# A two-stage sandwich kernel: where row maxima, key loads and query loads stand in the first attention, and where the last norms stand

## The chip, the cores and the metric

The program runs on one core of one Trainium2 chip. The metric is the time of one execution in microseconds on the device. TensorE (PE in the rows) does matmuls and transposes, VectorE (DVE) reduces and combines, ScalarE (ACT) copies and applies functions, GpSimd (POOL) does small element-wise work, and SyncE (SP) issues all DMAs of this program on one queue. The engines run their own instruction streams in order and wait for each other through semaphores.

## The reference

The input is x, 2048 rows of 128 channels.

```python
x = x + _layernorm(_L0_attn_ref(_layernorm(x), w_attn, w_proj))
x = x + _layernorm(_L0_ffn_ref(_layernorm(x), Wqkv, q_scale, k_scale, Wo, ...))
```

The first part is causal attention with 16 heads of 8 channels over all 2048 rows: `softmax(q k^T / sqrt(8)) v`, then a projection. The second part is six layers; each has a windowed attention (16 heads of 64, windows of 32 rows, one window of look-back) and a gated feed-forward, both with a residual. The last line adds the norm of the second part's result to x.

## The kernel before, in words

**First attention.** The 2048 rows are four chunks of 512 rows; with four heads at a time (a quad) that makes 16 blocks. Block b covers the queries of chunk b // 4 and the heads of quad b % 4. Each block needs the maximum of every score row before its exponentials, and the kernel gets it from a pass of its own:

- A *unit* is 128 queries of one head against one chunk of keys: TensorE multiplies them into one of three score banks (`scores_qk`, line 586; the mask is added at line 589 on the diagonal chunk), and VectorE reduces the bank to one column of `mpart` (`maxima`, line 453). A unit is 512 keys wide, on the diagonal chunk 128, 256, 384 or 512. Blocks 0 to 3 have 16 units each, blocks 4 to 7 have 32, and so on to 64.
- When a block's units are done, VectorE joins them (`row_max`), TensorE turns the 128x16 result (`turn_max`, line 596), ScalarE negates and copies it (`copy_max`), GpSimd splits it into three bf16 parts (`split_max`), and SyncE writes these as three more rows of the block's queries (`place_max`, line 355). With them the score matmul itself subtracts the maximum.
- The block's own work is a loop over steps of 128 keys (4, 8, 12 or 16 steps): four score matmuls (`scores_kq`, line 607), two exponentials on ScalarE (line 524), four value matmuls (`values`, line 625).

Units and `turn_max` of later blocks stand between the matmuls of earlier blocks' steps, in the order that `lay_out` writes down before the program is built: a small planner that keeps TensorE's clock in cycles (`now`) and VectorE's (`reader`), and has rules for when a unit is `due`, `held` or `free` and when a turn may be put. The first `FIRST` units come ahead of the loop.

The queries lie in four slots (`q_rows`), so block b + 4 can be loaded when block b's score matmuls are done. Queries and keys are first split into bf16 parts, stored to DRAM and read back (`store_queries`, `store_keys`, `load_queries`, `load_keys`); one `load_keys(c)` is three DMAs of 384 KB, one `load_queries(b)` three of 96 KB. All of these and `place_max` stand in one written order on SyncE's queue:

```python
store_queries(3)
store_keys(3)
load_keys(1)
place_max(0)
place_max(1)
load_keys(2)
load_keys(3)
for b in range(BLOCKS):
    if 1 <= b and b + 1 < BLOCKS:
        place_max(b + 1)
    if b + QSLOTS < BLOCKS:
        load_queries(b + QSLOTS)
```

**Six layers.** These run as a software pipeline over chunks of four 128-row tiles, each chunk in four slots (k = 0 to 3) written out per engine; tiles of several ages share a slot. The last two chunks only drain: in them the feed-forward of the layer's last two chunks of rows is finished. `add_ffn` (line 1176) writes the layer's output Y of one 512-row chunk, at k = 3.

**Last norm.** After the layers the block of engine programs ends, semaphores are cleared, and a new one begins: 16 transposes of Y into four fresh banks (line 1545), then for each 512-row chunk statistics on VectorE (lines 130 to 137), a power on GpSimd (line 143), the normalised rows (line 149), the residual (line 1559), and a store by SyncE.

## Time and profile before

| | us |
|---|---|
| median of 3 runs | 2288.2 |
| lowest and highest run | 2286.68, 2292.41 |
| profiled execution, its own time | 2297.92 |
| span of its instructions | 2294.1 |
| first attention in the span, to its last exponential | 0 to 535.1 |
| six layers, to the last write of Y | about 600 to 2275.95 |
| last norm, to the end of the span | 2275.95 to 2294.1 |

The profiled execution is 9.7 us above the median of the runs; the span leaves 3.8 us of its time outside. Times inside the span count from its first instruction. A granted clock of 1.00 is 2.4 GHz on TensorE, 0.50 is 1.2 GHz.

### The profile page before, as it was taken

The page shows a single profiled execution, that of the slowest core. Times are in us where ns is not written, and L with a number is a line of the kernel's source. Part 1 is how long each engine was busy: PE and PEld are TensorE (multiplying, and loading weights), DVE is VectorE, ACT ScalarE, POOL GpSimd, SP SyncE. Part 2 cuts the span into 40 slices and gives each one's busy share as a digit, 9 for nine tenths or more (in the row PEclk, how much of TensorE's full clock was granted, in tenths as well). Part 3 has the DMA queues.
Part 4 walks back from the last instruction along what each step waited for, and adds up shares of the span by engine and source line. Part 5 has one row for each costly group of instructions (what it writes and reads, how often), then busy time and mean ns, then how long its engine had stood idle before and what let it go on. Part 6 is the DMA issues. An engine that isn't in the chain of part 4 may idle for free. (4 is left out here: it accounts for less than half of the span.)

```text
span 2294.1 us, 54326 instructions
## 1 busy us (share of the span) xinstructions
PE 2142.2 (93%) x21396; PEld 1312.6 (57%) x21396; DVE 1943.0 (85%) x2696; ACT 1773.8 (77%) x2166; POOL 1152.2 (50%) x507
## 2 busy tenths in 40 slices
PE   5899999996699999999999999999999999999994
PEld 2333333323276666666666666666666666766662
DVE  6588899904599999989998999989999899999983
ACT  2345556694488899899898899889999899899872
POOL 1000000002476676766766766756766666767640
PEclk7689999998799999999999999999999999999998
DMA  5200000003011111111211111111111111211110
GB/s 144 54 16 12 12 6 12 1 1 90 10 44 33 29 57 47 48 29 29 65 39 39 38 38 47 47 39 29 56 41 36 41 36 47 57 35 36 35 29 28
DMA packets 54860, 88.07 MB, mean 38 GB/s; under 512 B 16265, under 2 KB 37575, under 8 KB 54599
## 3 DMA queue, kind: packets, MB, share of 16 engines
q1 hardware_dynamic: 54599, 84.46, 13.3%
q8 instruction: 180, 2.95, 0.5%
q14 instruction: 81, 0.66, 0.1%
HBM read 29.51 MB, written 4.19 MB: 15 GB/s over the span
## 5 line engine op out<-in xcount | busy, mean ns | idle before, releaser
L969 POOL TENSOR_TENSOR prod_s<-qk_n,tab 128x1024 f32<-128x1024 f32 x192 | 450.6, 2369 | 506.1 <-DVE qk_n L1104 506.1
L1371 PE MATMUL pj<-wqkv_sb,xs 128*128 128x512 f32 x1152 | 574.4, 622 | 15.8 <-ACT xs L1227 10.4
L1053 POOL TENSOR_TENSOR rnorm<-ssum,minus_half 128x32 f32<-128x32 f32 x96 | 521.4, 5431 | 20.3 <-DVE ssum L1098 20.1
L524 ACT ACTIVATE probs<-st 128x1024 f32<-128x1024 f32 (+3 forms) x320 | 272.3, 895 | 207.6 <-PE st L612 105.9
L453 DVE TENSOR_REDUCE mpart<-sc 128x1 f32<-128x512 f32 (+3 forms) x640 | 347.6, 604 | 79.0 <-PE sc L589 49.4
L1371 PEld LDWEIGHTS pj<-wqkv_sb,xs 128*128 128x128 f32 x1152 | 198.6, 192 | 181.8 <-issue 156.0
L1118 DVE TENSOR_TENSOR prod_c<-prod_c,prod_s 128x1024 f32<-128x1024 f32 x192 | 234.9, 1224 | 5.6 <-POOL prod_s L969 2.3
L1111 DVE TENSOR_TENSOR prod_c<-qk_n,tab 128x1024 f32<-128x1024 f32 x192 | 234.6, 1222 | 3.3
L1092 DVE TENSOR_REDUCE ssum<-squares 128x16 f32<-128x1024 f32 x192 | 224.7, 1212 | 10.4 <-ACT squares L1238 10.4
L1380 PEld LDWEIGHTS tb<-ident,prod_c 128*128 128x128 f32 x1536 | 177.0, 141 | 88.5 <-issue 78.7
L410 POOL CAST nm<-negm 16x128 bf16<-16x128 f32 x16 | 4.5, 281 | 433.5 <-ACT negm L503 433.5
L586 PE MATMUL sc<-k_rows,q_rows 72*128 72x512 bf16 (+3 forms) x640 | 207.6, 376 | 14.0 <-DMA q_rows<-q_parts 5.4
L1238 ACT ACTIVATE squares<-pj 128x1024 f32<-128x1024 f32 x192 | 197.0, 1026 | 29.4 <-PE pj L1371 27.1
L1380 PE MATMUL tb<-ident,prod_c 128*128 128x128 f32 x1536 | 201.2, 274 | 19.2 <-ACT qbd L1252 17.0
L1399 PEld LDWEIGHTS sb<-kt,qbd 128*64 128x64 f32 x6144 | 192.4, 138 | 41.1 <-issue 41.1
L1425 PEld LDWEIGHTS ub<-ptbd,v_odd 128*64 128x64 f32 x3072 | 157.5, 138 | 87.4 <-issue 83.6
L1399 PE MATMUL sb<-kt,qbd 128*64 128x64 f32 x6144 | 205.7, 225 | 0.0
L607 PE MATMUL st<-q_rows,k_rows 75*128 75x512 bf16 (+3 forms) x640 | 188.3, 362 | 18.1 <-DMA q_rows<-nm 15.7
L1425 PE MATMUL ub<-ptbd,v_odd 128*64 128x64 f32 x3072 | 190.9, 226 | 14.4 <-issue 7.3
L1252 ACT ACTIVATE qbd<-tb 64x1024 f32<-64x1024 f32 x192 | 194.9, 1015 | 9.3 <-PE tb L1380 8.2
L1279 ACT ACTIVATE ptbd<-ub 64x1024 f32<-64x1024 f32 x192 | 195.3, 1017 | 2.5 <-PE ub L1410 1.3
L1433 PE MATMUL ub<-ot,wo_sb 128*128 128x128 f32 x1536 | 187.3, 275 | 2.5 <-ACT ot L1286 2.5
(134 smaller groups left out, 3800.0 us busy)
## 6 DMA issues: line engine op xcount, KB each, us to landing
v_odd<-v_even SPq DMA_DIRECT2D x96, 384.0 KB, 3.5
v_odd<-v_even SPq DMA_DIRECT2D x96, 128.0 KB, 3.4
wqkv_sb<-in_L_ffn_Wqkv_dram SPq DMA_DIRECT2D x18, 512.0 KB, 3.7
q_rows<-q_parts SPq DMA_DIRECT2D x48, 96.0 KB
k_rows<-k_parts SPq DMA_DIRECT2D x12, 384.0 KB
wo_sb<-in_L_ffn_Wo_dram SPq DMA_DIRECT2D x6, 512.0 KB, 4.0
rot<-const_rot_dram SPq DMA_DIRECT2D x1, 2048.0 KB, 10.7
w_sb<-in_L_ffn_W_dram SPq DMA_DIRECT2D x6, 341.0 KB
```

The source lines that it names most:

```text
L453: v.tensor_reduce(mpart[b % 2][:, 4 * hh + ii, kc:kc + 1], sc_bank[unit_slot[k] % SC][:, 0:width(ii, kc, chunk_of(b))], AX.X, ALU.max).the ...
L524: a.activation(probs[n % 2][:, 2 * r:2 * r + 2, off:BANK], st_bank[r][:, :, off:BANK], ACT.Exp, scale=float(DK) ** -0.5).then_inc(exp_done ...
L586: mm = pe.matmul(bank[:, 0:n], q[0:QROWS, hh, ii * P:(ii + 1) * P], k_rows[0:QROWS, kc, h, 0:n], start=True, stop=not last, skip_group_che ...
L969: eng.tensor_tensor(dst[:, :, ::-1, :], src, table.broadcast_to([P, HEADS, 2, DIM_HEAD // 2]), ALU.mult).then_inc(sin_done[p], 1)
L1053: g.tensor_tensor(rnorm[:].rearrange("p k h -> p (k h)"), ssum[:].rearrange("p k h -> p (k h)"), minus_half[:, 0:2 * HEADS], ALU.pow).then ...
L1092: v.tensor_reduce(ssum[:, p, :], squares[p][:], AX.X, ALU.add).then_inc(summed[p], 1)
L1111: v.tensor_tensor(prod_c[p][:], qk_n[p][:], tab[s][:, 2 * p, :].unsqueeze(1).broadcast_to([P, HEADS, DIM_HEAD]), ALU.mult).then_inc(cos_do ...
L1118: v.tensor_tensor(prod_c[p][:], prod_c[p][:], prod_s[p][:], ALU.add).then_inc(added[p], 1)
L1371: last = pe.matmul(pj[:, r * BANK:(r + 1) * BANK], xs[s][:], wqkv_sb[:, cols], start=True, stop=True)
L1380: last = pe.transpose(tb[:, a * P:(a + 1) * P], prod_c[p][:].rearrange("p h d -> p (h d)")[:, a * P:(a + 1) * P], ident[:])
L1399: last = pe.matmul(sb_[64 * g:64 * g + 64, col:col + 2 * WINDOW], qbd[:, pair, win, :, :].rearrange("p h q -> p (h q)"), kt[s][:, pair, wi ...
L1425: last = pe.matmul(dst, vals[:, col:col + DIM_HEAD], ptbd[:, pair, g, :, h * WINDOW:(h + 1) * WINDOW], start=True, stop=True, skip_group_c ...
```

## The change

Four things are edited.

1. SyncE's order. The first chunk's keys are loaded by quads (`load_first_keys(q)`, three DMAs of 96 KB each) behind the queries of the same quad. `place_max(0)` stands ahead of the last query, key-quad and second-chunk key loads. `place_max(1)` comes behind these. The keys of chunks 2 and 3 are loaded behind the queries of blocks 8 and 10.
2. 32 instead of 26 units stand ahead of the loop.
3. The planner. It now also reckons with the units ahead of the loop and with the time at which a block's maximum can have been placed (`PLACING`); units may be due one step earlier, and a turn is put as soon as its maxima are reckoned to be made, most often in a block's first step instead of its third.
4. The last norm is done inside the last two chunks of the layers, in banks that the layers no longer use (`pj`, `tb`), with the first two 512-row chunks at k = 2, the third at k = 3, the fourth behind the last `add_ffn`. The last phase of its own is gone, and the layers' semaphores are cleared behind the stores.

```diff
-            k_loaded = [sem1(f"k_loaded{c}") for c in range(NCH)]
+            k_loaded = {c: sem1(f"k_loaded{c}") for c in range(1, NCH)}
+            first_keys = [sem1(f"first_keys{q}") for q in range(QUADS)]
...
-            FIRST, FIRST_TURN = 26, 20
+            FIRST, FIRST_TURN = 32, 20
+
+            PLACING = 28 * BANK
...
-                                due = of <= b or (of == b + 1 and j >= (1 if chunk_of(b) == 0 else 2))
+                                due = of <= b or (of == b + 1 and j >= 1)
...
-                                if not due and (held or free > now + 100):
+                                waiting = turn in made and turn <= b + 1 and max(now, begins) > made[turn] + 700
+                                if waiting or (not due and (held or free > max(now + 100, begins - 700))):
                                     break
...
-                                if late or (now > made[turn] + 700 and now > freed[-SC] + 200):
+                                if late or max(now, begins) > made[turn] + 700:
                                     now = max(now, freed[-SC] + 200, made[turn] + 500) + 300
                                     freed.append(now + 2000)
+                                    placed[turn] = now + PLACING
...
+                    def load_first_keys(quad):
+                        sp.wait_ge(parts_stored[1], 16)
+                        heads = slice(QUAD * quad, QUAD * (quad + 1))
+                        for b in range(PARTS):
+                            sp.dma_start(k_rows[b * PARTS * DK:(b + 1) * PARTS * DK, 0, heads, :],
+                                         k_parts[0, heads, :, :, :].rearrange("h d a t -> (d a) h t")
+                                         ).then_inc(first_keys[quad], 16)
...
                     load_queries(0)
-                    load_keys(0)
+                    load_first_keys(0)
                     store_queries(1)
                     store_keys(1)
                     load_queries(1)
+                    load_first_keys(1)
                     store_queries(2)
                     store_keys(2)
                     load_queries(2)
-                    load_queries(3)
+                    load_first_keys(2)
                     store_queries(3)
                     store_keys(3)
+                    place_max(0)
+                    load_queries(3)
+                    load_first_keys(3)
                     load_keys(1)
-                    place_max(0)
-                    place_max(1)
-                    load_keys(2)
-                    load_keys(3)
                     for b in range(BLOCKS):
-                        if 1 <= b and b + 1 < BLOCKS:
+                        if b + 1 < BLOCKS:
                             place_max(b + 1)
                         if b + QSLOTS < BLOCKS:
                             load_queries(b + QSLOTS)
+                        if b in (4, 6):
+                            load_keys(b // 2)
...
+            def outputs_at(l, c, k):
+
+                if isinstance(l, int) and l == DEPTH:
+                    return {(0, 2): (0, 1), (0, 3): (2,), (1, 3): (3,)}.get((c, k), ())
+                return ()
...
+                    def out_stats(m):
+                        v.wait_ge(l_full, m + 1)
+                        stats3(v, m, tiles_of(out_bank[m]))
+
+                    def out_rows(m):
+                        apply3(v, m, yrow_tiles(m), tiles_of(out_bank[m])).then_inc(normed3, 1)
...
+                            for m in outputs_at(l, c, k):
+                                out_stats(m)
+                            for m in outputs_at(l, c, k):
+                                out_rows(m)
...
+                    def turn_out(m):
+                        pe.wait_ge(y_made, chunk_done(LAST_CHUNKS + m))
...
```

How the instructions stand now, at the three places of which the prediction speaks. First SyncE's queue from the fourth chunk's stored keys on, with the semaphores that an instruction waits for; `nm` is a block's split maximum. Before:

```order
L332 DMA k_parts<-part 128x1536 [waits r2_made]
L338 DMA k_rows<-k_parts 24x16x512 [waits parts_stored3]
L338 DMA k_rows<-k_parts 24x16x512 x2
L355 DMA q_rows<-nm 1x16x128 [waits n3_made]
L355 DMA q_rows<-nm 1x16x128 x2
L355 DMA q_rows<-nm 1x16x128 [waits n3_made]
L355 DMA q_rows<-nm 1x16x128 x2
L338 DMA k_rows<-k_parts 24x16x512 [waits parts_stored5]
L338 DMA k_rows<-k_parts 24x16x512 x2
L338 DMA k_rows<-k_parts 24x16x512 [waits parts_stored7]
L338 DMA k_rows<-k_parts 24x16x512 x2
L348 DMA q_rows<-q_parts 24x1x2048 [waits st_full1,parts_stored2]
```

And of the change:

```order
L356 DMA k_parts<-part 128x1536 [waits r2_made]
L387 DMA q_rows<-nm 1x16x128 [waits n3_made]
L387 DMA q_rows<-nm 1x16x128 x2
L380 DMA q_rows<-q_parts 24x1x2048 [waits parts_stored0]
L380 DMA q_rows<-q_parts 24x1x2048 x2
L370 DMA k_rows<-k_parts 24x4x512 [waits parts_stored1]
L370 DMA k_rows<-k_parts 24x4x512 x2
L362 DMA k_rows<-k_parts 24x16x512 [waits parts_stored3]
L362 DMA k_rows<-k_parts 24x16x512 x2
L387 DMA q_rows<-nm 1x16x128 [waits n3_made]
L387 DMA q_rows<-nm 1x16x128 x2
L380 DMA q_rows<-q_parts 24x1x2048 [waits st_full1,parts_stored2]
```

The first block's maximum now goes ahead of three loads, the second's behind them, and the queries of block 4 no longer have two chunks of keys ahead of them.

Second, TensorE where the loop over blocks begins (`st` is written by the block's own score matmuls, `sc` by units; the number behind `q_rows` is the slot, here the block). Before:

```order
L586 MATMUL sc1<-k_rows,q_rows1 128x128
L589 MATMUL sc1<-mask_qk,ident_bf 128x128
L586 MATMUL sc2<-k_rows,q_rows1 128x256
L589 MATMUL sc2<-mask_qk,ident_bf 128x128
L607 MATMUL st0<-q_rows0,k_rows 128x512
L612 MATMUL st0<-mask_kq,ident_bf 128x128
L607 MATMUL st0<-q_rows0,k_rows 128x512
```

And of the change:

```order
L622 MATMUL sc2<-k_rows,q_rows1 128x512
L625 MATMUL sc2<-mask_qk,ident_bf 128x128
L622 MATMUL sc0<-k_rows,q_rows2 128x128
L625 MATMUL sc0<-mask_qk,ident_bf 128x128
L622 MATMUL sc1<-k_rows,q_rows2 128x256
L625 MATMUL sc1<-mask_qk,ident_bf 128x128
L643 MATMUL st0<-q_rows0,k_rows 128x512
L648 MATMUL st0<-mask_kq,ident_bf 128x128
L622 MATMUL sc2<-k_rows,q_rows2 128x384
L625 MATMUL sc2<-mask_qk,ident_bf 128x128
L632 MATMUL sc0<-ident,mrow1 16x128
L643 MATMUL st0<-q_rows0,k_rows 128x512
```

All of block 1's units and two of block 2's stand ahead of block 0's first score matmul, and block 1's maxima are turned one unit behind it. In the loop, blocks 0 to 4 then hold 22, 16, 20, 19 and 53 units (before 20, 20, 15, 26 and 47).

Third, VectorE from the last feed-forward of the last but one chunk on, of the change:

```order
L1225 SCALAR_TENSOR_TENSOR hid<-sb,b_col,gate 113x512
L130 BN_STATS ln_stats<-pj 128x6 x4
L134 BN_AGGR ln_mv<-ln_stats 128x2 x4
L137 TENSOR_SCALAR ln_rstd<-ln_mv 128x4
L130 BN_STATS ln_stats<-pj 128x6 x4
L134 BN_AGGR ln_mv<-ln_stats 128x2 x4
L137 TENSOR_SCALAR ln_rstd<-ln_mv 128x4
L149 TENSOR_SCALAR yrow<-pj,ln_mv,ln_rstd 128x128 x4
L1237 TENSOR_TENSOR xin<-xin,yrow 128x512
L149 TENSOR_SCALAR yrow<-pj,ln_mv,ln_rstd 128x128 x4
L1237 TENSOR_TENSOR xin<-xin,yrow 128x512
L1242 SCALAR_TENSOR_TENSOR Y<-sb,b_col,Z 128x512
```

Before, the Y row followed the `hid` row at once; two of the four output chunks now stand between them.

## Rows read from the trace of the kernel before

**Rows 1.** The page's first part: busy time, share of the span, instructions.

```profile
PE 2142.2 (93%) x21396; PEld 1312.6 (57%) x21396; DVE 1943.0 (85%) x2696; ACT 1773.8 (77%) x2166; POOL 1152.2 (50%) x507
```

**Rows 2.** Stretches: length; busy PE, PEld, DVE, ACT, POOL; PE clock; DMA share, GB/s.

```profile
56.00:67.00 11.00, 10.79 (x50) 5.04 (x51) 4.94 (x11) 3.67 (x4) 0.00 (x0) 0.50 0.00 0
...
91.00:111.00 20.00, 17.97 (x82) 6.54 (x83) 9.40 (x14) 6.39 (x10) 1.35 (x4) 0.50 0.07 19
111.00:132.00 21.00, 16.96 (x142) 7.52 (x140) 17.04 (x33) 8.41 (x14) 1.44 (x5) 0.99 0.08 25
132.00:149.00 17.00, 16.50 (x63) 5.38 (x63) 10.63 (x24) 5.18 (x7) 1.25 (x4) 0.50 0.03 8
...
241.00:248.00 7.00, 7.00 (x24) 1.88 (x23) 4.21 (x9) 2.20 (x3) 1.40 (x4) 0.51 0.00 0
...
248.00:460.00 212.00, 210.24 (x1381) 67.27 (x1380) 196.25 (x355) 128.16 (x152) 6.99 (x20) 1.00 0.02 7
...
460.00:536.00 76.00, 73.18 (x513) 17.40 (x513) 0.00 (x0) 67.74 (x81) 1.40 (x4) 1.00 0.01 1
```

**Rows 3.** TensorE in order of time, 34 to 130 us: start, us, instruction, idle before.

```profile
34.25 0.26 PE L586 MATMUL sc<-k_rows,q_rows 72*128 72x128 bf16 x1 [3.82 <-DMA k_rows<-k_parts]
...
43.60 0.42 PE L596 MATMUL sc<-ident,mrow 128*16 128x128 f32 x1
...
56.05 0.59 PE L607 MATMUL st<-q_rows,k_rows 75*128 75x512 bf16 x1 [9.38 <-DMA q_rows<-nm]
...
75.87 0.39 PE L607 MATMUL st<-q_rows,k_rows 75*128 75x512 bf16 x1 [3.28 <-DMA q_rows<-nm]
...
93.03 0.61 PE L586 MATMUL sc<-k_rows,q_rows 72*128 72x512 bf16 x1 [5.41 <-DMA q_rows<-q_parts]
...
129.86 0.61 PE L607 MATMUL st<-q_rows,k_rows 75*128 75x512 bf16 x2 [1.87 <-DMA q_rows<-nm]
```

**Rows 4.** SyncE's queue in order of time, 22 to 79 us: issue begins, us.

```profile
22.68 1.41 SPq L338 DMA_DIRECT2D k_rows<-k_parts  x3
...
38.69 3.50 SPq L338 DMA_DIRECT2D k_rows<-k_parts  x3
46.03 26.71 SPq L355 DMA_DIRECT2D q_rows<-nm  x6
72.79 6.02 SPq L338 DMA_DIRECT2D k_rows<-k_parts  x6
```

**Rows 5.** Groups by line and shape, 0 to 560 us: busy us, mean ns, idle before.

```profile
L453 DVE TENSOR_REDUCE mpart<-sc 128x1 f32<-128x512 f32 x448 | 281.5, 684 | 31.3 <-PE sc L586 27.1 <-PE sc L589 2.2
...
L453 DVE TENSOR_REDUCE mpart<-sc 128x1 f32<-128x384 f32 x64 | 35.6, 556 | 32.5 <-PE sc L589 32.0
...
L453 DVE TENSOR_REDUCE mpart<-sc 128x1 f32<-128x256 f32 x64 | 26.8, 418 | 10.7 <-PE sc L589 10.7
...
L453 DVE TENSOR_REDUCE mpart<-sc 128x1 f32<-128x128 f32 x64 | 18.1, 282 | 4.5 <-PE sc L589 4.5
```

**Rows 6.** All engines in order of time, 2228 us to the end.

```profile
2251.16 0.75 DVE L1176 SCALAR_TENSOR_TENSOR Y<-sb,b_col,Z 128x512 f32<-128x512 f32 x1 [7.12 <-PE sb L1466]
...
2265.59 0.75 DVE L1169 SCALAR_TENSOR_TENSOR hid<-sb,b_col,gate 114x512 f32<-114x512 f32 x1 [7.44 <-PE sb L1458]
...
2275.20 0.75 DVE L1176 SCALAR_TENSOR_TENSOR Y<-sb,b_col,Z 128x512 f32<-128x512 f32 x1 [3.11 <-PE sb L1466]
...
2276.96 1.94 PE L1545 MATMUL fbank<-ident,Y 128*128 128x128 f32 x16 [1.79 <-PEq L73]
2277.63 0.89 DVE L130 BATCH_NORM_STATS2 ln_stats<-fbank 128x6 f32<-128x128 f32 x4 [1.67 <-PE fbank L1545]
...
2279.22 1.01 POOL L143 TENSOR_TENSOR ln_rstd<-ln_rstd,minus_half 128x4 f32<-128x4 f32 x1 [21.27 <-DVE ln_rstd L137]
...
2289.29 1.36 DVE L149 TENSOR_SCALAR yrow<-fbank,ln_mv,ln_rstd 128x128 f32<-128x128 f32 x4
2290.68 0.69 DVE L1559 TENSOR_TENSOR xin<-xin,yrow 128x512 f32<-128x512 f32 x1
```

More of the change, by code:

```diff
@@ L264, in lay_out @@
                 users += [("unit", k) for k in range(FIRST_TURN, FIRST)]
-                now, reader, freed, k, turn, made, ends = 0, 0, [0] * len(users), FIRST, 1, {0: 0}, {}
+                now, reader, freed, k, turn, made, ends = 0, 0, [], FIRST, 1, {}, {}
+                for n, (kind, which) in enumerate(users):
+                    if n >= SC:
+                        now = max(now, freed[-SC] + 200)
+                    if kind == "turn":
+                        now += 300
+                        freed.append(now + 2000)
+                        placed = {0: now + PLACING}
+                        continue
+                    of, u = ALL_UNITS[which]
+                    hh, ii, kc = units_of(of)[u]
+                    w = width(ii, kc, chunk_of(of))
+                    now += w + P
+                    reader = max(reader, now + 480) + 5 * w // 2 + 144
+                    freed.append(reader)
+                    if u == len(units_of(of)) - 1:
+                        reader += 500
+                        made[of] = reader
                 for b in range(BLOCKS):
@@ L271, in lay_out @@
                             first = k
+                            begins = placed[b] if j == 0 and place == 0 else now
                             while k < len(ALL_UNITS):
                                 of, u = ALL_UNITS[k]
-                                due = of <= b or (of == b + 1 and j >= (1 if chunk_of(b) == 0 else 2))
+                                due = of <= b or (of == b + 1 and j >= 1)
                                 held = (of >= b + QSLOTS or of - 2 not in made
@@ L858, in sandwich_kernel @@
             f_bank = [sb_[:, r * BANK:(r + 1) * BANK] for r in range(2)]
+            out_bank = [bank[:, r * BANK:(r + 1) * BANK] for bank in (pj, tb) for r in range(2)]
             def per(name, count):
@@ L1030, in _ @@
                     run_slots(sp, chunk)
+                    for n in range(NT // 4):
+                        sp.wait_ge(out_made, n + 1)
+                        rows = slice(4 * n, 4 * n + 4)
+                        sp.dma_start(out[:, n * BANK:(n + 1) * BANK, :].rearrange("a (n p) c -> p (a n) c", p=P),
+                                     xin[:, rows, :]).then_inc(stored, 16)
+                    sp.wait_ge(stored, 16 * (NT // 4))
                     for q, count in ((consts_loaded, CONSTS), *((q, DEPTH) for q in w_loaded),
@@ L1459, in feature @@
                                       stop=True).then_inc(full[j], 1)
+                    def turn_out(m):
+                        pe.wait_ge(y_made, chunk_done(LAST_CHUNKS + m))
+                        pe.wait_ge(*((v_made, done(LAST_TILE)) if m < 2 else (turn_taken[1], done(LAST_TILE))))
+                        for k in range(4):
+                            t = 4 * m + k
+                            last = pe.transpose(out_bank[m][:, k * P:(k + 1) * P], Y[:, 1 + t * P:1 + (t + 1) * P], ident[:])
+                        last.then_inc(l_full, 1)
                     def ffn_out(f):
@@ L1525, in chunk @@
                                 project(n - 2, 2, (k - 2) % XS)
+                            for m in outputs_at(l, c, k):
+                                turn_out(m)
                     start_ahead(pe, "tensor")
```

53 lines of the change are left out of this document (13 added, 40 removed).

## The prediction

> **What bounds the kernel now.** I read the page's first part, then stretches of the span, then TensorE and SyncE in order of time where the stretches differ. On the page TensorE is busy for 93% of the span and VectorE for 85% [rows 1], but that is an average over three phases. The change touches the first attention and the end, so these are read by themselves.
>
> In the first attention the undisturbed pace is VectorE's. From 248 to 460 us it is busy for 196.25 of 212 us at a granted clock of 1.00 on TensorE, a share of 0.926; from 460 us on it has nothing left, and ScalarE sets the pace with 67.74 busy us of 76 [rows 2]. So the phase is as long as VectorE needs for its maxima, plus a rest of steps that ScalarE paces. What lengthens the first part is that VectorE is not fed before 150 us. Its share is 4.94 of 11 us from 56 us on, 9.40 of 20 from 91 us on, 10.63 of 17 from 132 us on, all three at a clock of 0.50 [rows 2].
>
> TensorE in order of time shows why: it waits 3.82 us for the first keys, 9.38 for block 0's placed maximum, 3.28 for block 1's, 5.41 for block 4's queries, 1.87 for block 4's maximum [rows 3]. SyncE's queue shows what is late. Block 0's maximum is issued at 46.03, behind second-chunk keys whose issue began at 38.69 and took 3.50 us, and TensorE gets it at 56.05. Block 1's is issued by 72.74 (46.03 + 26.71); only then two more chunks of keys go out, for 6.02 us, and block 4's queries come behind them [rows 3, 4].
>
> At the end, the last Y is written at 2275.95 (2275.20 + 0.75), and 18.15 us of the span follow, almost all one chain on VectorE [rows 6].
>
> **The change part by part.**
>
> *Start and first maximum.* The first keys are issued at 22.68 in 1.41 us and used at 34.25 [rows 3, 4]. A quarter of the bytes is needed now; TensorE is busy until 30.43 (34.25 - 3.82), so at most 3.82 us go, and I take them: a quarter of the 10.2 us from end of issue to use would have them there at about 26.6. Block 0's turn came 9.35 us after the first unit (43.60 - 34.25), so now at 39.8; 2.43 us later the placing is issued (46.03 - 43.60), at 42.2. How long placing takes with no keys ahead is bounded above by block 1's, issued by 72.74 and used at 75.87, that is 3.1 us behind the issue; the issue of three DMAs is taken from the first keys' 1.41. That gives 42.2 + 1.4 + 3.1 = 46.7. The 34 units now ahead give nearly the same: a block's 16 are four each of 0.628, 0.556, 0.418 and 0.283 us (281.5 / 448, and so on [rows 5]), 7.5 us; two blocks, two more units (0.7) and two joins, which I take at 0.2 each, below the 0.283 of the narrowest unit, make 16.2, and 30.43 + 16.2 = 46.6. With a handover block 0 starts at 47 instead of 56.05: **9.0 us**. Bounds: 4 if stores ahead hold the placing as long as the keys did (42.2 + 10.0 = 52.2), 10 if VectorE alone counts.
>
> *Block 0.* It has the same 20 units behind its first score matmul as before, so I keep its 16.5 us (75.87 - 3.28 - 56.05), mostly at the low clock. It ends at 63.5. The wait of 3.28 us for block 1's maximum goes: its turn now stands at block 0's start, and its placing waits on SyncE behind the first placing, queries, a key quad (1.4 us of issue each) and the second chunk's keys (3.5), from 42.2 to 49.9. Even with the 10.0 us that the first placing took behind such keys it lands at 59.9. **3.3 us**, with a cover of 3.6; without it, the 3.3 come back.
>
> *Blocks 1 to 3.* They took 54.0 us (129.86 - 75.87). The waits for block 4's queries and maximum go: the queries have no keys ahead and are issued at block 0's end, and the first unit that needs them stands in block 1's third step; turns stand in the first steps, a block of about 10 us ahead of their use. Then VectorE sets the time: 36 units of 512, 7 of 384, 6 each of 256 and 128 (by the counts of the new order) are 22.6 + 3.9 + 2.5 + 1.7 us, with three joins of 0.2 31.3; at 0.926 that is 33.8: **20.2 us**. Bounds: 22.7 at a share of one, about 0 if the clock stays low (below).
>
> *Block 4 and on.* VectorE's work is the same 640 units, and at block 4's start 109 are done, where 107 were. The 17 us at the low clock from 132 us on ran at 0.63 of VectorE's time, which costs 17 x (1 - 0.63 / 0.926) = 5.4 us; they followed the 1.87 us wait, which goes. But in block 4 seventeen units now stand in one place, sixteen of them on the diagonal and narrow; the similar run in block 8 ended in the 7 us at 0.51 from 241 us on [rows 2], worth 7 x (1 - 0.60 / 0.926) = 2.5. **3 us**, between -2 and 9. The steps that ScalarE paces stay.
>
> *The six layers* run the same instructions: 0.
>
> *Last norm.* Behind the last Y there remains one chunk: four transposes until statistics can start, 0.67 us (2277.63 - 2276.96); statistics to the power, 1.59; power 1.01; rows and residual 2.08 (2291.37 - 2289.29); store 2.73 (2294.1 - 2291.37); with handovers 8.2 instead of 18.15 [rows 6]. The semaphore clearing now stands behind the stores; the old phase change, 2275.95 to 2276.96, bounds it at 1.0, nothing at the least, and I take 0.5. **9.4 us**, between 8 and 10. The other three chunks lie in idle time: two of 1.6 + 2.1 us each, 7.4 with the powers between, where VectorE waited 7.12 us before 2251.16; the third, 4.7 us, in the 7.44 before 2265.59 [rows 6]. The first may push the third chunk's Y by some 0.5 us; VectorE's next work there waits on TensorE anyway, so 0, with a bound of 1.5.
>
> **Sum.** 9.0 + 3.3 + 20.2 + 3 + 9.4 = 44.9. Against the profiled execution's 2297.9 that is 2253.0; the median of the runs is 9.7 lower, so **2243**.
>
> **A rule against a row.** From 56 to 67 us TensorE was busy for 10.79 of 11 us and its clock stayed at 0.50 [rows 2]; I keep that for the new block 0. The Trainium skill's page "TensorE: Matmul & The Clock Gate", section "What's actually happening", has the throttle as the default state, which activity releases. By that rule block 0 would come up soon after its start, the first rival here; the row speaks against it.
>
> The first chunk's keys are also split from three DMAs of 384 KB into twelve of 96. By rows the nine more issues cost SyncE 9 x 0.47 = 4.2 us [rows 4], spread over a queue that waits for block 0's maximum anyway; the sum stands. The Trainium skill's page "DMA: Bandwidth & Descriptors", section "Bandwidth", advises batches of 1 MiB or more, which speaks against the quarters; by that rule they would move at a lower rate and hold what is queued behind them, the second rival.
>
> **The rivals.**
>
> *The clock comes up with the work* (17%). VectorE gets 0.926 instead of 0.45 of its time in block 0's 11 us, 11 x (1 - 0.45 / 0.926) = 5.7, and block 4's dip of 2.5 stays out: 2235. For it: no wait of over 2 us is left. Against it: rows at 0.50 with TensorE all but full.
>
> *The first maximum is late all the same* (10%): the stores or the quarters hold it to 52, 5 us later: 2248.
>
> *The clock stays low through blocks 1 to 3* (16%). At 0.50 VectorE got 0.45 to 0.63 of its time; 31.3 us at 0.55 are 57 instead of 33.8, so 2266 if all of it stays low, 2255 for half. For it: narrow units keep TensorE lightly loaded. Against it: from 111 to 132 us the clock was 0.99 in just such blocks, and the low stretches from 91 and 132 us on followed waits that go [rows 2, 3].
>
> *Early turns wait* (4%). A turn put before its maxima are joined holds TensorE while VectorE finishes: at most three banks and a join, 3 x 0.628 + 0.2 = 2.1 us, for 15 turns 31: 2274 at the worst.
>
> *Slower than before* (3%): the low clock again, but as the state in which the phase stays. Each us at 0.50 loses 1 - 0.55 / 0.926 = 0.41. It takes 44.9 / 0.41 = 110 us more of it, from block 1's start at 63.5 to about 173, to eat the whole gain; low until 230 (166 us, 68 lost) it gives 2311.
>
> The forecast itself has 50%, with 2237 to 2250 as its own range. The range for 8 in 10 reaches from 2230, below the first rival, to 2259, inside the third, whose half price it takes in. A measurement of this kernel can tell about 0.3%, 7 us, from no change. All cases but the last end beyond that on the fast side, save the far ends of the third and fourth: faster 0.95, the same 0.02, slower 0.03.
>
> **What would show it.** TensorE's first score matmul of block 0 at about 47 with a wait under 1 us (first term); of block 1 near 63.5 with none (second); of block 4 near 97, with no wait for queries or maxima over 1 us and a clock of 1.00 from about 58 on (third); the last exponential near 500 instead of 535 (fourth); the span's end 8 to 9 us behind the last Y (fifth). Wrong would make it: a clock at 0.50 beyond block 0, a placing that lands with the second chunk's keys, or a gap on VectorE in the layers' last two chunks that moves the last Y.

## The result

The changed kernel took 2237.3 us (median of 4 runs, 2236.67 to 2237.97) against 2288.6 of the kernel before: a ratio of 0.9774, 95% interval 0.9757 to 0.9791. The gain is 51.3 us where 44.9 were forecast; the time lies 5.7 us below the 2243, inside the range and at the lower edge of the forecast's own 2237 to 2250. By the number alone the first rival's 2235 would be nearer; what tells the two apart is when the clock came up in block 0 (below). On another chip the same kernel took 2237.9 us, ratio 0.9746 (0.9727 to 0.9765).

The page's first part of the kernel after, to set against [rows 1]; VectorE's share rose from 85 to 87%:

```profile
PE 2122.1 (95%) x21396; PEld 1305.7 (58%) x21396; DVE 1939.1 (87%) x2696; ACT 1773.7 (79%) x2166; POOL 1151.4 (51%) x507
```

The first attention in stretches, the columns as in [rows 2]:

```profile
35.00:47.00 12.00, 10.95 (x51) 5.13 (x52) 10.83 (x26) 0.54 (x2) 1.44 (x5) 0.52 0.52 144
47.00:61.00 14.00, 14.00 (x100) 7.27 (x98) 8.68 (x21) 5.70 (x9) 1.63 (x5) 0.68 0.63 100
61.00:93.00 32.00, 31.44 (x274) 14.19 (x272) 29.05 (x58) 18.24 (x29) 3.90 (x11) 1.00 0.10 30
93.00:100.00 7.00, 5.59 (x43) 2.24 (x42) 7.00 (x18) 2.43 (x3) 0.00 (x0) 1.00 0.13 42
100.00:107.00 7.00, 7.00 (x24) 1.81 (x23) 4.28 (x9) 2.19 (x3) 1.39 (x4) 0.53 0.01 2
107.00:199.00 92.00, 90.19 (x661) 33.30 (x658) 83.39 (x159) 53.38 (x69) 4.18 (x12) 1.00 0.20 40
```

From 61 to 93 us, blocks 1 to 3, VectorE is busy for 29.05 of 32 us (0.908) at a clock of 1.00. In [rows 2] VectorE had 0.45 to 0.63 of its time wherever the clock was 0.50, and 0.47 from 91 to 111 us, within these blocks. Low clock is left at the start (35.5 to 56.0 us), for 7 us behind the narrow units of block 4 (93 to 100 us), and for 3.4 in block 8.

TensorE in order of time, against [rows 3], and below it all its waits that the view lists from 30 us to the last exponential (us in total, times, longest):

```profile
30.28 0.22 PE L622 MATMUL sc<-k_rows,q_rows 72*128 72x128 bf16 x1
...
38.49 0.42 PE L632 MATMUL sc<-ident,mrow 128*16 128x128 f32 x1
...
45.21 0.63 PE L643 MATMUL st<-q_rows,k_rows 75*128 75x512 bf16 x1
...
60.18 0.38 PE L643 MATMUL st<-q_rows,k_rows 75*128 75x512 bf16 x1
...
92.76 0.38 PE L643 MATMUL st<-q_rows,k_rows 75*128 75x512 bf16 x1
```

```profile
PE sc L622 <- DVE mpart L487: 6.0, 27, 0.3
PE st L643 <- ACT probs L558: 1.6, 6, 0.3
PE sc L632 <- DVE mpart L487: 0.5, 1, 0.5
```

No wait for a DMA is left. The five of [rows 3] came to 23.8 us (3.82 + 9.38 + 3.28 + 5.41 + 1.87), and with a sixth, 1.17 us for block 3's maximum at 114.06, which the rows do not show, it was 24.9. SyncE's queue shows why, against [rows 4]: the first maximum is issued at 40.92 (46.03 before), ahead of the second chunk's keys (46.29), the second at 48.60, block 4's queries at 59.51.

```profile
22.69 1.30 SPq L370 DMA_DIRECT2D k_rows<-k_parts  x3
...
40.92 1.84 SPq L387 DMA_DIRECT2D q_rows<-nm  x3
42.81 2.10 SPq L380 DMA_DIRECT2D q_rows<-q_parts  x3
44.95 1.30 SPq L370 DMA_DIRECT2D k_rows<-k_parts  x3
46.29 1.32 SPq L362 DMA_DIRECT2D k_rows<-k_parts  x3
48.60 1.81 SPq L387 DMA_DIRECT2D q_rows<-nm  x3
59.51 2.12 SPq L380 DMA_DIRECT2D q_rows<-q_parts  x3
```

And the end, against [rows 6], the last Y and what follows it:

```profile
2227.05 0.75 DVE L1242 SCALAR_TENSOR_TENSOR Y<-sb,b_col,Z 128x512 f32<-128x512 f32 x1 [3.10 <-PE sb L1544]
...
2228.56 0.89 DVE L130 BATCH_NORM_STATS2 ln_stats<-tb 128x6 f32<-128x128 f32 x4 [0.75 <-PE tb L1536]
...
2230.14 1.01 POOL L143 TENSOR_TENSOR ln_rstd<-ln_rstd,minus_half 128x4 f32<-128x4 f32 x1 [19.42 <-DVE ln_rstd L137]
2231.18 1.36 DVE L149 TENSOR_SCALAR yrow<-tb,ln_mv,ln_rstd 128x128 f32<-128x128 f32 x4 [1.12 <-POOL ln_rstd L143]
2232.58 0.69 DVE L1237 TENSOR_TENSOR xin<-xin,yrow 128x512 f32<-128x512 f32 x1
```

The span ends at 2236.0, 8.2 us behind the last Y (2227.05 + 0.75), where 18.15 were.

Where the time came from, on the two profiled executions (2297.92 and 2237.84 us, 60.1 apart; the one before lay 9.3 above its median, the one after 0.5):

| term | forecast | measured |
|---|---|---|
| block 0's first score matmul, 56.05 to 45.21 | 9.0 | 10.8 |
| block 0, 19.82 to 14.97 | 3.3 | 4.9 |
| blocks 1 to 3, 53.99 to 32.58 | 20.2 | 21.4 |
| block 4 to the last exponential, 405.2 to 399.0 | 3 | 6.2 |
| six layers, last exponential to last Y, 1740.9 to 1736.0 | 0 | 4.9 |
| behind the last Y, in the span, 18.15 to 8.2 | 9.9 | 9.9 |
| outside the span, 3.8 to 1.8 | -0.5 | 2.0 |

The measured terms add up to these 60.1 us, 8.8 more than the 51.3 between the medians, so they show where two executions differ and are not shares of the 51.3. The 4.9 us of the layers are the clearest part of the difference that is not the change's.

### The profile page after: what moved, and what is told of

The parts are those of the page before. It is cut to its first block and busy times, and to the rows that moved or that the text cites. A ratio compares the mean times of both kernels' runs of the same rounds, so it can differ in the third digit from the quotient of the medians.

```text
span 2236.0 us, 54303 instructions
## 1 busy us (share of the span) xinstructions
PE 2122.1 (95%) x21396; PEld 1305.7 (58%) x21396; DVE 1939.1 (87%) x2696; ACT 1773.7 (79%) x2166; POOL 1151.4 (51%) x507
## 3 DMA queue, kind: packets, MB, share of 16 engines
q1 hardware_dynamic: 54707, 84.46, 13.6%
q8 instruction: 180, 2.95, 0.5%
## 5 line engine op out<-in xcount | busy, mean ns | idle before, releaser
L1441 PE MATMUL pj<-wqkv_sb,xs 128*128 128x512 f32 x1152 | 572.1, 619 | 16.2 <-ACT xs L1297 10.7
L1450 PE MATMUL tb<-ident,prod_c 128*128 128x128 f32 x1536 | 200.7, 274 | 17.2 <-ACT qbd L1322 17.1
L622 PE MATMUL sc<-k_rows,q_rows 72*128 72x512 bf16 (+3 forms) x640 | 200.1, 362 | 6.4 <-DVE mpart L487 6.0
L1495 PE MATMUL ub<-ptbd,v_even 128*64 128x64 f32 x3072 | 185.4, 222 | 5.4 <-issue 5.4
```

Source lines behind the costliest of these rows:

```text
L622: mm = pe.matmul(bank[:, 0:n], q[0:QROWS, hh, ii * P:(ii + 1) * P], k_rows[0:QROWS, kc, h, 0:n], start=True, stop=not last, skip_group_che ...
L1441: last = pe.matmul(pj[:, r * BANK:(r + 1) * BANK], xs[s][:], wqkv_sb[:, cols], start=True, stop=True)
L1450: last = pe.transpose(tb[:, a * P:(a + 1) * P], prod_c[p][:].rearrange("p h d -> p (h d)")[:, a * P:(a + 1) * P], ident[:])
L1495: last = pe.matmul(dst, vals[:, col:col + DIM_HEAD], ptbd[:, pair, g, :, h * WINDOW:(h + 1) * WINDOW], start=True, stop=True, skip_group_c ...
```

## The experiments

All ran with the kernel before on the same chip; its median in the five sets of runs was 2288.6 to 2296.2, so kernels of different sets are compared by their ratio and by their traces. "Waits" are TensorE's for DMAs in the first attention, from 30 us on; "low" is time at a granted clock of 0.50 from 30 to 250 us, by the trace's record of the clock; "a layer" is the distance between the same writes of Y in successive layers, over the first four such distances; the fifth reaches into the last chunks, which only drain. "Last exp." is the end of the last exponential of the one execution whose trace was taken.

| kernel | median us | ratio, 95% interval | waits | low | last exp. | a layer |
|---|---|---|---|---|---|---|
| before | 2288.6 | 1 | 24.9 | 85 | 535.1 | 272.9 to 277.2 |
| after | 2237.3 | 0.9774 (0.9757 to 0.9791) | 0 | 31 | 491.8 | 272.6 to 273.5 |
| after, second chip | 2237.9 | 0.9746 (0.9727 to 0.9765) | 0 | 44 | 497.8 | 272.3 to 273.2 |
| 1 norms alone | 2282.0 | 0.9946 (0.9930 to 0.9963) | 23.3 | 89 | 536.8 | 272.5 to 273.1 |
| 2 queue alone | 2280.6 | 0.9937 (0.9915 to 0.9958) | 11.2 | 78 | 524.4 | 272.7 to 273.9 |
| 3 planner alone | 2275.2 | 0.9913 (0.9885 to 0.9941) | 13.6 | 78 | 521.9 | 272.8 to 273.6 |
| 4 keys early | 2258.9 | 0.9842 (0.9805 to 0.9878) | 11.5 | 75 | 518.6 | 273.0 to 273.5 |
| 5 maximum late | 2248.9 | 0.9819 (0.9794 to 0.9844) | 11.1 | 38 | 501.8 | 272.9 to 273.6 |
| 6 keys whole | 2246.3 | 0.9797 (0.9774 to 0.9821) | 5.4 | 51 | 504.0 | 273.4 to 273.5 |
| 7 busy start | 2235.3 | 0.9759 (0.9724 to 0.9793) | 3.5 | 34 | 502.2 | 270.2 |
| 8 filled waits | 2251.0 | 0.9826 (0.9803 to 0.9849) | 4.8 | 27 | 504.2 | 270.2 |
| 9 more code | 2228.1 | 0.9718 (0.9702 to 0.9734) | 0 | 31 | 491.9 | 270.2 |
| 10 start filled | 2228.2 | 0.9716 (0.9687 to 0.9745) | 1.3 | 17 | 495.2 | 270.2 |
| 11 three additions | 2221.4 | 0.9678 (0.9660 to 0.9697) | 0 | 20 | 489.3 | 270.2 |

**1. The norms alone.** The kernel before with edit 4.

> The kernel before with the last norms inside the last chunks and nothing else of the change. Theory (the prediction's fifth term: the chain behind the last Y shrinks from 18.15 to 8.2 us and the norms' other work lies in idle time): 9 to 10 us below the kernel before, about 2279; last Y no later than before. Rival (the new work in the last chunks pushes the later Ys, so that part of the gain is lost): gain of 5 us or less, 2284 or more.

2282.0 us; by the ratio 12.4 us were gained (8.5 to 16.1). The span ends 8.2 us behind the last Y, and the part of the execution outside the span fell from 3.8 to 1.9 us: 9.9 + 2.0 explain it. The last Y came no later. The rival falls.

**2 and 3. SyncE's order alone, the planner alone.** Edit 1, and edits 2 and 3, each on the kernel before:

```diff
+                    place_max(0)
+                    load_queries(3)
+                    load_first_keys(3)
                     load_keys(1)
-                    place_max(0)
-                    place_max(1)
-                    load_keys(2)
-                    load_keys(3)
```

```diff
-            FIRST, FIRST_TURN = 26, 20
+            FIRST, FIRST_TURN = 32, 20
...
+            PLACING = 28 * BANK
```

> The kernel before with only SyncE's new order and the first keys by quads; 26 units ahead and the old planner. Theory (late DMAs are what starves VectorE): block 0's maximum lands about 9 us earlier and block 4's queries cost no 5.4 us, with some 8 us of the low clock that followed that wait; waits for the maxima of later blocks of 1 to 3 us each stay, since turns stand in a block's third step; gain about 22 us, 2266. Rival (the planner is what matters, earlier data finds no units to use it): gain of 10 us or less, 2279 or more.

> The kernel before with only the new planner and 32 units ahead; SyncE's old order. Theory (late DMAs): block 0's first score matmul stays at about 56 us, behind the second chunk's keys, but block 1's earlier turn lets its placing, the later keys and block 4's queries go out earlier, so the wait for the queries goes all the same and blocks 1 to 3 shorten: gain about 30 us, 2258; with the gain of the queue alone this adds up to more than both together give, since both remove the same wait. Rival (without the queue's order the planner has nothing to give): gain of 8 us or less, 2280 or more.

Both expectations missed: by the ratio the queue alone gave 14.5 us for some 22, the planner alone 20.0 for some 30. The queue alone took 10.7 us off the first attention (524.4 for 535.1), the planner alone 13.2; together they take 43.3 (37.3 on the second chip). I had expected the parts to overlap; they need each other instead. Blocks 1 to 3, from first exponential to first exponential, took 53.9 us before, 55.1 with the queue alone, 45.0 with the planner alone and 32.2 with both. In the queue's kernel block 0 starts early, but TensorE waits five times for a placed maximum, from block 1's on for one that is turned in the third step:

```profile
PE st L620 <- DMA q_rows<-nm: 11.2, 5, 2.5
```

and behind four of these waits the clock is low again. Three of them in stretches, as in [rows 2]:

```profile
61.00:73.00 12.00, 10.15 (x53) 4.54 (x53) 5.41 (x13) 4.27 (x5) 0.00 (x0) 0.58 0.09 25
...
78.00:90.00 12.00, 9.97 (x41) 3.39 (x42) 5.80 (x9) 4.16 (x5) 0.00 (x0) 0.58 0.10 28
...
94.00:110.00 16.00, 13.48 (x73) 5.93 (x65) 9.59 (x21) 4.38 (x6) 0.00 (x0) 0.59 0.07 21
```

Each begins with a wait of 1.9 to 2.3 us, and TensorE is then busy for the rest, yet VectorE gets 0.45 to 0.60 of the time. The planner's kernel keeps three waits, 3.6 us for keys, 5.5 for block 0's maximum and 4.5 for block 4's queries, and has as much low clock (78 us). So a part that removes about half the waits removes hardly any of the low clock. The 32 units and the planner's rules were not run apart.

**4. Later keys ahead of block 4's queries,** in the changed kernel:

```diff
+                        if b == 0:
+                            load_keys(2)
+                            load_keys(3)
                         if b + QSLOTS < BLOCKS:
                             load_queries(b + QSLOTS)
-                        if b in (4, 6):
-                            load_keys(b // 2)
```

> The changed kernel with the keys of chunks 2 and 3 loaded between block 1's placed maximum and block 4's queries, so that the queries stand behind six DMAs of 384 KB again. Theory (what counts is when the first maxima are issued; with those early even the keys fit ahead of the queries): 0 to 3 us above the changed kernel, 2237 to 2240. Rival (the keys ahead of the queries are the cost by themselves): block 4's queries late by 5 us or more again with a stretch of low clock behind, about 2250.

The rival holds, and by more than it said: the ratio loses 0.0068 against the changed kernel on its first chip and 0.0096 on its second, 16 to 22 us. The keys' issue took 11.27 us on SyncE's queue and the queries' 5.22; TensorE waited once, and was at the low clock for most of what followed:

```profile
PE sc L623 <- DMA q_rows<-q_parts: 11.5, 1, 11.5
```

```profile
66.00:97.00 31.00, 19.47 (x92) 7.26 (x89) 11.16 (x18) 6.92 (x11) 1.40 (x4) 0.56 0.30 57
```

The place of these two loads alone is worth 26.8 us of the attention (518.6 for 491.8), or 20.8 against the second chip's 497.8.

**5 and 6. First maximum late; first keys whole.**

```diff
                     store_keys(3)
-                    place_max(0)
                     load_queries(3)
                     load_first_keys(3)
                     load_keys(1)
+                    place_max(0)
```

```diff
-                        heads = slice(QUAD * quad, QUAD * (quad + 1))
+                        heads = slice(0, HEADS1)
...
-                    load_first_keys(1)
```

> The changed kernel with block 0's maximum placed behind the last queries, the last key quad and the second chunk's keys. Theory now (each wait costs itself and a stretch of low clock behind it, in which VectorE loses 0.41 us per us): the placing lands 6 to 9 us later, TensorE waits as long at block 0's start, and the clock comes back 10 to 20 us later; last exponential at 502 to 509 us instead of 491.8. Rival 1 (the wait costs only itself): 498 to 501, clock back at the usual 10 us behind block 0's start. Rival 2 (the 34 units ahead cover it): 494 or less.

> The changed kernel with the first chunk's keys loaded whole, three DMAs of 384 KB, where the first quad was. Theory (a quarter of the bytes lets the units start 3.8 us earlier): the first unit waits for the keys until about 34, block 0 starts 3 to 4 us later; last exponential at 495 to 500 us, the upper end if the clock stays low longer. Rival (the placed maximum, not the first unit, sets block 0's start, or the quads' nine more issues cost what they give): 493 or less.

With the late maximum (run 5) TensorE waits once:

```profile
PE st L643 <- DMA q_rows<-nm: 11.1, 1, 11.1
```

The attention ends 10.0 us later, at 501.8, on the border of theory and first rival. The clock comes back at 67.3, about as long behind block 0's start as in the changed kernel, and from then on:

```profile
67.00:111.00 44.00, 42.04 (x368) 19.35 (x367) 39.92 (x83) 22.69 (x37) 4.18 (x12) 1.00 0.09 29
```

Blocks 1 to 3 run as in the changed kernel. Here a wait while the clock is low anyway costs only itself; the theory that each wait brings a further stretch holds only where the clock was up.

Whole keys (run 6) hold the first unit for 5.4 us, block 0's first exponential comes 6.5 us later, which bears out the quads (3.8 were credited). The rest of the 12.2 us there is a longer low stretch in block 8, 17 us instead of 3.4. That stretch differs from execution to execution, for the changed kernel too; block 8 takes 39.06 us with none of it (run 5), 40.26 with 3.4, 41.67 with 6.8 (run 7) and 46.49 with 17.1 (run 6, and the second chip): 7.43 / 17.1 = 0.43 us lost per us, where the prediction had worked out 0.41.

**7. A busy start.** The changed kernel with one more matmul behind each unit ahead of the loop.

```diff
+                    def keep_busy():
+                        pe.matmul(st_bank[0][:, 0, 0:P], ident[:], ident[:], start=True, stop=True)
+
+                    pe.wait_ge(r1_made, NQK)
...
                         scores_qk(k)
+                        keep_busy()
```

> The changed kernel with one more 128x128 fp32 matmul behind each of the 32 units ahead of the loop, written to a bank that nobody reads; nothing of the computation is left out. Theory (the clock falls at 35.5 us because the narrow units, paced by VectorE, load TensorE lightly, not because of a wait): the granted clock stays at 1.00 through 56 us, block 0 shortens by about 4 us; last exponential at 487 to 489 us. Rival (the clock would fall all the same, and the extra matmuls only lie in the way): clock as in the changed kernel, 491.8 to 494.

Just ahead of 35.5 us, in the changed kernel and in this one:

```profile
30.40:35.50 5.10, 3.81 (x29) 1.56 (x26) 4.90 (x13) 0.60 (x1) 0.00 (x0) 1.00 0.87 237
```

```profile
30.40:35.50 5.10, 5.10 (x45) 4.36 (x45) 4.65 (x11) 0.55 (x1) 0.00 (x0) 1.00 0.82 239
```

And from there on in this one:

```profile
30.00:47.00 17.00, 16.89 (x142) 14.09 (x142) 15.75 (x38) 0.92 (x3) 1.40 (x4) 1.00 0.57 160
47.00:60.00 13.00, 9.55 (x94) 5.06 (x91) 8.51 (x21) 5.86 (x10) 2.79 (x8) 1.00 0.78 144
60.00:71.00 11.00, 10.97 (x57) 5.02 (x58) 5.26 (x12) 4.27 (x5) 0.00 (x0) 0.53 0.01 3
```

The clock does stay at 1.00, where the changed kernel has 0.52 from 35 us on: light load (3.81 of 5.10 us busy, no wait over 0.3 us) is what lowers it there. Block 0 starts at 45.87 without a wait and is done at 56.55 (60.03 - 3.48). But then TensorE comes too early for block 1's maximum, which is issued behind the second chunk's keys and used 11.0 us later:

```profile
49.04 1.81 SPq L387 DMA_DIRECT2D q_rows<-nm  x3
```

```profile
60.03 0.39 PE L643 MATMUL st<-q_rows,k_rows 75*128 75x512 bf16 x1 [3.48 <-DMA q_rows<-nm]
```

So block 1 starts at 60.03 for 60.18, and has a low stretch behind the wait. What the clock could give in block 0 is taken by the placing of block 1's maximum. The attention ends at 502.2, 10.4 later; block 1 takes 3.6 us longer, and blocks 4 and 8, whose low stretches are longer, 6.2. That the time is no worse comes from the layers, 270.2 us each, which no theory had foreseen (run 9).

**8. Filled waits.** The kernel of run 2, with matmuls that nobody reads ahead of four of its waits:

```diff
+                        if j == 0 and hh == 0 and 1 <= b <= 4:
+                            pe.wait_ge(exp_done[0], n)
+                            for k in range(8):
+                                pe.matmul(st_bank[0][:, 0, 0:P], ident[:], ident[:], start=True, stop=True)
                         if j == 0 and hh == 0:
                             pe.wait_ge(m_placed[b % 2], 16 * PARTS * (b // 2 + 1))
```

> The kernel of the second experiment (SyncE's order alone) with eight 128x128 fp32 matmuls ahead of the wait for the placed maxima of blocks 1 to 4, in a bank that is free and that nobody reads until it is written again; nothing of the computation is left out. The data comes no earlier; only TensorE is not idle while it waits. Theory (it is TensorE's idleness in these waits of 1.9 to 2.5 us that lowers the clock, and the low clock that costs): the low stretches behind the four waits, 44 us in all, go for the most part, and the last exponential comes 10 to 18 us earlier than the 524.4 of that kernel. Rival (the clock follows something else, the narrow units or the DMAs, or the waits cost only themselves): 522 to 527.

The same stretches as in run 2:

```profile
61.00:73.00 12.00, 11.48 (x112) 6.59 (x110) 7.84 (x20) 5.84 (x10) 1.39 (x4) 1.00 0.08 25
...
78.00:90.00 12.00, 11.37 (x101) 6.18 (x100) 8.75 (x17) 5.36 (x10) 1.39 (x4) 1.00 0.07 22
...
94.00:110.00 16.00, 15.27 (x119) 7.26 (x119) 12.51 (x24) 8.01 (x12) 1.39 (x4) 1.00 0.07 21
```

The order of the work and of the DMAs is that of run 2, and TensorE does more, not less. The low clock falls from 78 to 27 us and the attention by 20.2 (504.2), of which 2.6 lie in block 8, far from the filled waits; the other 17.6 are in the forecast's 10 to 18. The theory holds: it is TensorE's idleness in waits of about 2 us that lowers the clock, and the low clock that costs.

**9. More code ahead of the layers.** From the last exponential to the last Y runs 7 and 8 were 13.2 and 13.7 us shorter than the changed kernel, with the same instructions in the layers. Both have 128 more TensorE instructions ahead of the layers.

```diff
                     pe.wait_ge(const_made, 9)
+                    for k in range(64):
+                        pe.matmul(st_bank[0][:, 0, 0:8], ident_bf[:], ident_bf[:, 0:8], start=True, stop=True)
                     pe.wait_ge(w_loaded, 32)
```

> The changed kernel with 64 tiny bf16 matmuls (8 columns each) on TensorE before its first weights arrive, in the 4.7 us in which it waits there anyway; nothing reads them and nothing is left out. They bring the same 128 instructions more ahead of the layers as the two kernels with extra fp32 matmuls had, whose layers were 14 us shorter. Theory (where the layers' loop lies in TensorE's instruction stream decides whether it stops for instructions at each layer's end): each layer takes 270.2 us instead of 272.6 to 273.5, no stop for issue of over 1 us in the layers, attention unchanged at about 492 us, time about 2224. Rival (the extra matmuls shortened the layers in another way, by the clock or by chance): layers as in the changed kernel, 2236 to 2240.

As the theory said, the attention is unchanged (491.9) and each layer takes 270.2; the time is 2228.1 us for the expected 2224. From the last exponential to the last Y the five kernels with more code take 1722.2 to 1724.7 us, the other nine executions 1731.4 to 1740.9. TensorE's waits in the layers of the changed kernel have a group that is there in no kernel with 270.2 us a layer but for one of 0.6 us (runs 10 and 11); "issue" is time in which it waited for nothing that the profile shows:

```profile
PE ub L1495 <- issue: 7.4, 6, 1.4
```

One of these in order of time, in the middle of a row of like matmuls:

```profile
927.45 0.28 PE L1495 MATMUL ub<-ptbd,v_even 128*64 128x64 f32 x2
929.12 0.22 PE L1495 MATMUL ub<-ptbd,v_even 128*64 128x64 f32 x1 [1.40 <-issue]
```

With two waits for `v_even`, 3.0 us in all, that run 9 does not have either, the group makes up 10.4 of the 11.3 us by which run 9 is shorter from the last exponential to the last Y.

The DMA queue that brings instructions (packets, MB, share) over the whole span, in the changed kernel and in this one:

```profile
q8 instruction: 180, 2.95, 0.5%
```

```profile
q8 instruction: 177, 2.90, 0.5%
```

Three fetches of 16 KB fewer, though there is more code. The loop over the layers jumps back once per layer, and where its ends lie in these pieces moves with the code ahead of it. That more instructions ahead take the stops away is shown by the run; that the fetch behind the jump is the stop is argued from the queue. The Trainium skill's page "Runtime: NRT & Kernel Launch", section "Instruction fetch mechanics", has code refilled in blocks of 16 KiB, and a taken branch to a block that is not at hand as a stall; the sizes agree (2.95 MB in 180 pieces).

**10. The start filled.** Run 7 and, ahead of block 0's first score matmul:

```diff
+                        if j == 0 and hh == 0 and b == 0:
+                            for k in range(12):
+                                keep_busy()
```

> The kernel with the busy start and twelve more of the same fp32 matmuls ahead of the wait for block 0's placed maximum, where it waited 3.5 us and lost its clock again. Theory (light load and idle both let the clock fall; with both filled it stays at 1.00): no low stretch between 16 and 90 us, block 0 takes about 10 instead of 14.3 us, last exponential at 486 to 489 us if blocks 4 and 8 dip for no more than the 10 us of the changed kernel, up to 8 more if they dip longer. Rival (the clock falls in block 0 whatever is put there): 491 or more, with a low stretch before 75 us.

The clock stays at 1.00 from 16 to 101 us, as the theory said, and block 0 takes 11.74 us from its first exponential to block 1's (14.27). But the wait of 3.5 us in run 7 was for block 1's maximum and not, as expected here, for block 0's: the twelve matmuls stand where TensorE did not wait, and block 0 starts 2.7 us later, its maximum turned 1.3 us later (39.75). Block 1 starts where it did, again held by its own maximum:

```profile
60.30 0.39 PE L646 MATMUL st<-q_rows,k_rows 75*128 75x512 bf16 x1 [1.27 <-DMA q_rows<-nm]
```

Longer dips in blocks 4 and 8 (17 us for 10) leave the attention at 495.2, inside what the theory allowed for such dips. To gain at the start, block 1's maximum would have to come earlier too; no run tries that.

**11. The changed kernel on a second chip, and with three additions:** 40 tiny matmuls as in run 9; in the two places with 17 and 12 units each score matmul made twice; fp32 matmuls between the steps of the last chunk.

```diff
+                        if again:
+                            pe.matmul(bank[:, 0:n], q[0:QROWS, hh, ii * P:(ii + 1) * P],
+                                      k_rows[0:QROWS, kc, h, 0:n], start=True, stop=True, skip_group_check=True)
...
-                                    scores_qk(k)
+                                    scores_qk(k, len(unit_places[b, j, place]) > 8)
...
+                                keep_busy(l, c, 20)
```

> The changed kernel once more, on the chip of the next one, as its yardstick. Expected: first attention of 491 to 500 us (blocks 4 and 8 dip for 10 to 20 us in all), layers of 272.5 to 273.5 us each with a stop for instructions at each layer's end, 2236 to 2245 us.

> The changed kernel with three additions, none of which is read and none of which leaves anything out: 40 tiny matmuls before the weights arrive; in the two places of blocks 4 and 8 with 17 and 12 units each unit's score matmul made twice (with the 40, 138 more instructions ahead of the layers); and fp32 matmuls in an idle bank between the steps of the last chunk. Theory: layers of 270.2 us each (11 us less); no low clock behind those two places (3 to 4 us less); the clock up at the end, the last feed-forward's gaps shorter (2 to 3.5 us less); together 16 to 18 us below the changed kernel on the same chip, about 2221. Rival (only the instructions' place counts; doubled matmuls hold VectorE's units up by as much as the clock gives): 11 us below, 2226 or more, with the low stretches at 100 and 199 us still there.

The changed kernel came as expected on the second chip. With the additions it is 2221.4 against 2237.9 us on the same chip, 16.4 less, and the intervals do not touch. Behind block 4's narrow units the clock stays up, where it was 0.53:

```profile
93.00:100.00 7.00, 6.65 (x55) 3.51 (x54) 6.75 (x16) 2.43 (x3) 0.00 (x0) 1.00 0.14 44
100.00:107.00 7.00, 6.83 (x43) 2.25 (x41) 6.29 (x13) 3.42 (x5) 1.40 (x4) 1.00 0.00 0
```

Block 4 takes 29.12 us for 31.02 in the first execution of the changed kernel, block 8 39.62 for 40.26. The total came as forecast, its parts did not, and that is luck: against the second chip's execution 8.5 us lie in the attention, where 3 to 4 were forecast (6.9 of them in block 8, whose low stretch lasted 17 us there), and 8.9 between the last exponential and the last Y, where 13 to 14.5 were. There it is 1722.5 us, 2.2 less than in run 9 but no less than in runs 7, 8 and 10 (1722.2 to 1722.8), so that the matmuls between the last chunk's steps give anything is not shown. This version has the lowest ratio of the study.

## Why the prediction was right, and where not

**Start and first maximum (9.0, was 10.8).** The first unit came at 30.28 and the turn at 38.49, 1.3 us before its forecast; block 0 started at 45.21 with no wait, so its 34 units and not the placing set it. Run 6 shows the quads' part, run 5 that of the placing's place.

**Block 0 (3.3, was 4.9).** The wait of 3.28 us went. The 16.5 us kept for the block were 1.5 too many. The clock rose at 56.0, 10.8 us behind the block's start, as it had risen at 67.1, 11.0 behind it, before; what was left behind the rise took 4.2 us for 5.5. Block 1's maximum came about when reckoned (59.9): with run 7's 11.0 us from issue to use it was there at 59.6 (48.60 + 11.0, an estimate). But block 0 ended at 60.18 and not at 63.5, so the cover was some 0.6 us and not 3.6; a little faster, and a part of the wait would have been back. The first rival did not come: the start is spent at 0.50 all the same, as the row against the rule said. Its price of 5.7 us in block 0 was too high besides, as run 7 shows: with the clock up all through block 0, block 1 started 0.15 us earlier.

**Blocks 1 to 3 (20.2, was 21.4).** VectorE set the pace, at a share of 0.908 for the assumed 0.926, with no DMA wait and a clock of 1.00. Runs 2, 3 and 8 show what the term did not say: the waits in these blocks were 8.5 us (5.41 + 1.17 + 1.87), and more than half of the gain is low clock, 27 us of it before, some 11.7 at 0.43 us per us (an estimate). Most of it comes only when both parts are there. I had sized the queue's and the planner's shares by their waits, and both expectations missed.

**Block 4 on (3, was 6.2, on the second chip about 0).** The low stretch behind the narrow units came as feared, 7 us at block 4, and block 4 gave 2.0 us (32.99 to 31.02), where 5.4 - 2.5 = 2.9 were reckoned. Block 5 gave 1.9 (23.27 to 21.40) that the term did not have: it has no low clock before or after, and takes 21.4 in run 3 and 23.3 in run 2, so the planner's order gives this. Block 8 gave 1.3. How long its low stretch lasts changes from execution to execution, 3.4 us on the first chip and 17 on the second, and with it the term, so that it is partly luck how near the 3 comes.

**The layers (0, was 4.9).** Not the change: the stop for instructions is there in both kernels (7.3 and 7.4 us in all), and the kernels without more code ahead have 272.3 to 273.9 us a layer, but for one of 274.7 and one of 277.2 in the profiled execution before, whose cause stays open. From the last exponential to the last Y the 1736.0 us of the changed kernel are those of runs 2 and 3, 1736.3 and 1735.4, which have none of the new work there; it is the execution before that is long. Nor did the new work move the last Y in run 1: it comes 216.5 us behind the last Y of the layer before it, where 216.4 were. In the changed kernel this distance was 219.9 us on the first chip and 216.5 on the second, and 218.2 in runs 2 and 3.

**Last norm (9.4, was 11.9).** The chain is 8.2 us, as forecast. The half microsecond taken off for clearing semaphores had the wrong sign: outside the span 3.8 to 4.4 us are spent in every kernel with the extra phase, 1.8 to 1.9 in every one without it.

**The rivals.** Early turns wait: one turn, 0.5 us. First maximum late: no wait. The low clock through blocks 1 to 3 did not come, but runs 2 to 4 have it in much of these blocks: two loads of keys put ahead of the queries were enough for 16 us or more.

## What to carry to other kernels

Where a wait leaves the clock low behind it, price both, and don't count on half the gain from removing half the waits; what two edits give alone doesn't add up to what they give together. Where a wait can't be removed, matmuls that nobody reads can fill it, if they don't delay what is waited for. Before blaming an edit for a few microseconds per turn of a loop, look whether TensorE stops in its turns without a wait that the profile shows: here 128 instructions more ahead of the loop removed such stops.

## What the hardware showed that I had not expected

Waits of 1.9 to 2.5 us, ended by matmuls that keep TensorE busy, were followed by 10 to 14 us at 0.50, and eight matmuls in each prevented that. Waits of 1.17 us (kernel before, at 114.06) and 1.27 (run 10, at 60.30) had no low clock right behind them. TensorE's clock also fell with no wait over 0.3 us, where VectorE paced narrow units (busy 5.59 of 7 us at 93 us), and stayed up where each unit's matmul was made twice (6.65 of 7). And 64 matmuls of 8 columns at the very start made the layers, half a millisecond later, 11.3 us shorter.
